# Sixteen expert steps of image 0 moved into image 1's scan, with one product of the scan written in place

**Profile.** One profiled execution on the slowest core, in us unless ns is written; L12 is line 12 of the kernel. 1 busy time (PEld: TensorE's weight loads), 2 busy tenths in 40 slices (PEclk: granted clock), 3 DMA queues, 4 the chain that ended last, 5 costly groups with the idle time before them and its releaser, 6 DMA issues.

```text
span 824.6 us, 6062 instructions; the slowest of 8 cores (818.3 to 824.6 us)
## 1 busy us (share of the span) xinstructions
PE 592.5 (72%) x1944; PEld 216.0 (26%) x1944; DVE 620.7 (75%) x528; ACT 373.4 (45%) x487; POOL 460.0 (56%) x261
## 2 busy tenths in 40 slices
PE   6856999826665565565898955666576666699998
PEld 2733443301111111111243311111111111244443
DVE  1598316969999899999449369999989999613443
ACT  4333647848473143332384549564243333053432
POOL 1594001218999977766206807999987767336000
PEclk9888999956677686676799966657656575699999
DMA  8000000143522662222003151542482222212422
GB/s 249 1 1 1 1 1 0 32 108 92 136 79 77 140 166 78 76 77 76 1 2 71 39 133 51 123 108 76 111 196 76 76 78 76 64 26 63 105 66 62
DMA packets 25265, 61.68 MB, mean 75 GB/s; under 512 B 3666, under 2 KB 4962, under 8 KB 25234
## 3 DMA queue, kind: packets, MB, share of 16 engines
q1 hardware_dynamic: 24370, 59.73, 28.6%
q10 hardware_dynamic: 864, 1.57, 1.0%
HBM read 47.07 MB, written 1.64 MB: 59 GB/s over the span
## 4 chain that ended last, share of the span: by engine, by line
PE 28%; DVE 25%; POOL 20%; issue 14%; DMA 6%; ACT 4%; SPq 1%; ACTq 0%; POOLq 0%; DVEq 0%
DVE arena L1364 13%; POOL arena L1570 11%; PE ps L873 6%; PE ps L861 5%; DMA arena<-arena 4%; DVE ps L1349 4%; POOL arena L1591 3%; ACT arena L1101 2%; PE ps L822 2%; POOL arena L1560 2%; PE ps L546 2%; PE ps L664 2%; POOL arena L1553 2%; PE ps L673 2%; POOL arena L1551 2%
## 5 line engine op out<-in xcount | busy, mean ns | idle before, releaser
L1570 POOL TENSOR_TENSOR arena<-arena 128x1024 f32<-128x1024 f32 x126 | 293.9, 2353 | 114.6 <-DVE arena L1364 110.4
L1364 DVE TENSOR_TENSOR_SCAN arena<-arena,ps 128x1024 f32<-128x1024 f32 x128 | 285.1, 2268 | 0.0
L1101 ACT ACTIVATE arena<-arena,a_neg 128x1024 f32<-128x1024 f32 x128 | 144.1, 1143 | 223.3 <-DVE arena L1364 163.4
L804 PE MATMUL ps<-arena,sum_w 128*64 128x512 f32 x512 | 194.3, 901 | 52.4 <-POOL arena L1570 48.6
L1349 DVE TENSOR_TENSOR ps<-arena,ps 128x1024 f32<-128x1024 f32 x128 | 149.5, 1213 | 17.9 <-DMA arena<-arena 17.9
L778 PE MATMUL ps<-parts,sel_bc 96*64 96x512 bf16 x256 | 57.4, 542 | 137.3 <-DVE ps L1349 136.7
L804 PEld LDWEIGHTS ps<-arena,sum_w 128*64 128x64 f32 x512 | 46.6, 193 | 161.2 <-issue 83.3
L1136 ACT ACTIVATE arena<-ps,vec 128x512 f32<-128x512 f32 x64 | 43.9, 687 | 87.4 <-PE ps L861 87.4
L1591 POOL TENSOR_TENSOR arena<-arena,w_head 128x512 f32<-128x512 f32 x32 | 46.9, 1466 | 61.4 <-ACT arena L1136 29.7
L873 PE MATMUL ps<-arena,w 128*128 128x512 f32 x128 | 66.6, 611 | 3.7 <-POOL arena L1591 3.7
L778 PEld LDWEIGHTS ps<-parts,sel_bc 96*64 96x64 bf16 x256 | 11.7, 130 | 217.9 <-DVE ps L1349 211.7
(11 more groups left out here) (159 smaller groups left out, 709.5 us busy)
## 6 DMA issues: line engine op xcount, KB each, us to landing
arena<-bc_dram SPq DMA_DIRECT2D x128, 256.0 KB, 4.0
arena<-arena SPq DMA_DIRECT2D x42, 256.0 KB, 3.8
w_head<-cw_dram SPq DMA_DIRECT2D x32, 256.0 KB, 3.6
arena<-arena ACTq DMA_DIRECT2D x6, 256.0 KB, 4.0
x_in<-in_x SPq DMA_DIRECT2D x2, 512.0 KB, 6.2
w<-in_W SPq DMA_DIRECT2D x1, 1024.0 KB
out<-y SPq DMA_DIRECT2D x4, 256.0 KB, 3.1
w_mamba<-in_mamba SPq DMA_DIRECT2D x1, 768.0 KB
```

The lines of the kernel that those rows point to most:

```text
L804: mm = pe.matmul(ps[CG * i:CG * i + CG, Y_BANK + hf, :], sum_w[:], half(hb[:, unit(k, i) % NHB, :], hf), start=False, stop=(pr == PAIRS_S ...
L1101: act.activation(da[:, unit(k, i) % NDA, :], dt[d][:, SPP * b + i, :], ACT.Exp, scale=a_neg[:, d, SPP * b + i, pr:pr + 1]).then_inc(da_rea ...
L1364: dve.tensor_tensor_scan(hb[:, n % NHB, :], da[:, n % NDA, :], u_banks(i), 0.0, ALU.mult, ALU.add).then_inc(h_scanned, 1)
L1570: pool.tensor_tensor(hb[:, n % NHB, :], hb[:, n % NHB, :], cb[:, k % NC, :], ALU.mult).then_inc(hc_ready, 1)
```

**Starting point.**

| Stretch of the span, us | What runs | PE busy | DVE busy | ACT busy | POOL busy | granted TensorE clock |
|---|---|---|---|---|---|---|
| 380 to 470 (90) | end of scan 0, gate, experts 0 to 15, convolutions of image 1 | 79.73 | 56.06 | 41.89 | 40.06 | 0.89 |
| 470 to 510 (40) | rest of image 1's x_proj and dt, first steps of its scan | 22.64 | 30.99 | 26.84 | 13.53 | 0.66 |
| 510 to 590 (80) | first half of image 1's scan | 50.72 | 80.00 | 43.40 | 79.14 | 0.67 |
| 590 to 685 (95) | second half of it | 63.06 | 92.63 | 30.70 | 70.75 | 0.63 |
| 725 to 824 (99) | the other expert steps | 96.35 | 33.42 | 41.88 | 20.47 | 0.98 |

**Task.**

```python
x = x + window_attention(ln2d(x)); x = x + mlp(ln2d(x))      # block 1
t = tokens(x)                                               # 1024 x 128
n = ln(ln(t))                                               # block 2: two Mamba directions
for d in (forward, backward):
    xs, z = split(n_d @ in_proj.T); xs = silu(conv4(xs))    # 256 inner channels
    dt, B, C = x_proj(xs); dt = softplus(dt @ dt_proj.T + b)
    h[l] = exp(dt * A) * h[l-1] + dt * B[l] * xs            # 16 states a channel
    y_d = (sum_s h * C + xs * D) * silu(z) @ out_proj.T
t = t + y_f + y_b + ln(t)
n = ln(t)                                                   # block 3: 8 experts, top 2
cw = top2(softmax(n @ gate_w + gate_b))
t = t + sum_e cw[:, e] * (gelu(n @ W1[e] + b1[e]) @ W2[e] + b2[e])
```

**Modification.** The 16 steps leave the stretch between the scans; each runs in one step of image 1's scan, from step 15 on, with one table load for Gelu before it and one back. They need two PSUM banks (4 and 5). These come from the scan of both images: the product of unit 1 is now made first, into U; the product of unit 0 is then written over B itself. So B of the next step can be spread only once unit 0's scan has read the bank, and the waits follow. The sync queue's order is changed a little: the second doubling of dt and u goes ahead of the load of C.

```diff
+E_SCAN, E_SLAG = 15, 2
-    order += experts(0, range(0, E_CUT), lag=EARLY_LAG) + [("project 1", 1, 0), ("conv 1", 1, 0)]
-    order += experts(0, range(E_CUT, EHALF), lag=EARLY_LAG)
-    order += [("summed", 0, j) for j in range(EHALF - EARLY_LAG, EHALF - 2)]
+    order += [("project 1", 1, 0), ("conv 1", 1, 0)]
...
+def in_scan(img, k):
+    return img == 1 and E_SCAN <= k < E_SCAN + EHALF
...
+        hx_scan = [a(0.5 * i, HALF) for i in range(NX)]
+        hx_late = [a(at, HALF) for at in (32, 32.5, 33, 33.5, 26, 26.5, 27, 27.5)]
+        H_BANK, S_BANK = 4, 5
...
         def u_banks(i):
-            return ps[:, U_BANK + HALVES * i:U_BANK + HALVES * i + HALVES, :].rearrange("p f t -> p (f t)")
+            at = (B_BANK, U_BANK)[i]
+            return ps[:, at:at + HALVES, :].rearrange("p f t -> p (f t)")
...
@@ sync: scan loop
                 for k in range(STEPS):
+                    for c in INPUTS_AT.get(k - 1, ()):
+                        double_second(sp, img, c)
                     if k + NC < STEPS:
                         c_load(img, k + NC)
-                    for c in INPUTS_AT.get(k - 1, ()):
-                        double_second(sp, img, c)
...
+                    if img and k == STEPS // 2 - 2:
+                        weights(0, range(NW))
+                    if in_scan(img, k) and (k - E_SCAN) % EBLK == 0 and k - E_SCAN >= EBLK:
+                        weights(0, [NW - 1 + (k - E_SCAN) // EBLK])
@@ tensor: spread
-                    pe.wait_ge(ub_ready, signal(ub_ready, img, SPP * k))
+                    pe.wait_ge(h_scanned, signal(h_scanned, img, SPP * (k - 1) + 1))
@@ tensor: scan
+                i = k - E_SCAN
+                if in_scan(img, k):
+                    hidden(0, i)
                 if k + 1 < STEPS:
                     spread(img, k + 1)
                 if k >= 1:
                     sum_states(img, k - 1)
+                if in_scan(img, k - E_SLAG):
+                    summed(0, i - E_SLAG)
@@ tensor: hidden
+                if img == 0 and 0 < i <= EHALF:
+                    pe.wait_ge(e_act, signal(e_act, 0, i))
@@ scalar: scan
+                if in_scan(img, k):
+                    act.preload_act_table_set("gelu_and_others")
+                    hidden(0, k - E_SCAN)
+                    tables()
@@ vector: product
-                else:
+                elif i:
                     dve.wait_ge(h_scanned, signal(h_scanned, img, unit(k - 1, i) + 1))
+                if i == 0:
+                    dve.wait_ge(ub_ready, signal(ub_ready, img, SPP * k + 1))
@@ vector: states
-                dve.wait_ge(ub_ready, signal(ub_ready, img, n + 1))
+                dve.wait_ge(ub_ready, signal(ub_ready, img, SPP * (k + 1) - i))
@@ vector: scan
+                    product(img, k, 1)
                     product(img, k, 0)
-                    product(img, k, 1)
...
                 if k == STEPS:
                     gated(img, DIRS * BLK - 1)
+                    if img:
+                        summed(0, EHALF - 1)
```

More of the change, by code:

```diff
@@ L51 @@
 LAG = 3
-E_CUT = 6
 NW = 3
 E_BESIDE = 2, 2, 2, 4, 2
-EARLY_LAG = 6
 NX = 8
@@ L114, in schedule @@
     order += [(st, img, 0) for st, img in between]
-    order += experts(0, range(0, E_CUT), lag=EARLY_LAG) + [("project 1", 1, 0), ("conv 1", 1, 0)]
-    order += experts(0, range(E_CUT, EHALF), lag=EARLY_LAG)
-    order += [("summed", 0, j) for j in range(EHALF - EARLY_LAG, EHALF - 2)]
+    order += [("project 1", 1, 0), ("conv 1", 1, 0)]
     for st in LAST:
         order += [(st, 1, 0)]
-        if st == "x_proj 0":
-            order += [("summed", 0, j) for j in range(EHALF - 2, EHALF)]
     order += [("scan", 1, k) for k in range(STEPS + 1)]
@@ L308, in build @@
         cwb = w_head[:].rearrange("p k c -> p (k c)")[:, 0:NW * HALF].rearrange("p (k t) -> p k t", k=NW)
-        hx = [a(at, HALF) for at in (32, 32.5, 33, 33.5, 26, 26.5, 27, 27.5)]
+        hx_scan = [a(0.5 * i, HALF) for i in range(NX)]
+        hx_late = [a(at, HALF) for at in (32, 32.5, 33, 33.5, 26, 26.5, 27, 27.5)]
         cwt = both_t[:]
@@ L325, in expert_bank, with sum_bank, hx @@
         def expert_bank(img, i):
-            return 1 + i % 4 if img else (1, 4)[i // EHALF] + i % 3
+            return 1 + i % 4 if img else H_BANK if i < EHALF else 4 + (i - EHALF) % 3
+        def sum_bank(img, i):
+            return S_BANK if img == 0 and i < EHALF else ACC[i // EHALF]
+        def hx(img, i):
+            return (hx_scan if img == 0 and i < EHALF else hx_late)[i % NX]
         cw_dram = nc.dram_tensor("cw_dram", [IMAGES, EXPERTS, N], F32, kind="Internal").ap()
@@ L507, in _ @@
                 for k in range(STEPS):
+                    for c in INPUTS_AT.get(k - 1, ()):
+                        double_second(sp, img, c)
                     if k + NC < STEPS:
                         c_load(img, k + NC)
-                    for c in INPUTS_AT.get(k - 1, ()):
-                        double_second(sp, img, c)
                     for c in INPUTS_AT.get(k, ()):
                         double_first(sp, img, c)
-                if img == 0:
-                    weights(0, range(EXPERTS))
-            weights(0, range(EXPERTS, EXPERTS * HALVES))
+                    if img and k == STEPS // 2 - 2:
+                        weights(0, range(NW))
+                    if in_scan(img, k) and (k - E_SCAN) % EBLK == 0 and k - E_SCAN >= EBLK:
+                        weights(0, [NW - 1 + (k - E_SCAN) // EBLK])
+            weights(0, range(NW + EXPERTS - 1, EXPERTS * HALVES))
             weights(1, range(NW - 1))
@@ L745, in stage @@
                             pe.wait_ge(cwt_ready, signal(cwt_ready, img))
-                            pe.wait_ge(e_act, signal(e_act, 0, EHALF))
                             if c == 3:
@@ L754, in stage @@
                             pe.wait_ge(sp_raw, signal(sp_raw, img, CHUNKS))
-                            if img:
-                                pe.wait_ge(moe_out, signal(moe_out, 0, 1))
                         pe.matmul(ps[:, dt_bank(img, d, c), :], dt_t[96:96 + RANK, d, b, :], half(dtr[d], hf)[96:96 + RANK, :],
@@ L854, in hidden @@
                     pe.wait_ge(e_act, signal(e_act, img))
+                elif img == 0 and i == 0:
+                    pe.wait_ge(xn_ready, signal(xn_ready, 1, HALVES))
                 elif img == 0 and i == EHALF:
@@ L858, in hidden @@
                     pe.wait_ge(y_summed, signal(y_summed, 1, STEPS))
-                if i >= (behind if img else EHALF * hf + behind):
+                if img == 0 and i == EHALF + 1:
+                    pe.wait_ge(moe_out, 1)
+                if img == 0 and 0 < i <= EHALF:
+                    pe.wait_ge(e_act, signal(e_act, 0, i))
+                elif i >= (behind if img else EHALF * hf + behind):
                     pe.wait_ge(e_act, signal(e_act, img, i - behind + 1))
@@ L870, in summed @@
                     rows = half_rows[hf]
-                    pe.matmul(ps[:, ACC[hf], :], b2_rep[rows, :], half(cwt, img)[rows, :], start=True, stop=False)
+                    pe.matmul(ps[:, sum_bank(img, j), :], b2_rep[rows, :], half(cwt, img)[rows, :], start=True, stop=False)
                 pe.wait_ge(e_weighted, signal(e_weighted, img, j + 1))
-                pe.matmul(ps[:, ACC[hf], :], w2[:, e, hbk, :], hx[j % NX], start=False,
+                pe.matmul(ps[:, sum_bank(img, j), :], w2[:, e, hbk, :], hx(img, j), start=False,
                           stop=(e + hbk == EXPERTS)).then_inc(e_summed, 1)
@@ L1135, in hidden @@
                     act.wait_ge(e_summed, signal(e_summed, img, i - NX + 1))
-                act.activation(hx[i % NX], ps[:, expert_bank(img, i), :], ACT.Gelu, bias=b1[:, e, hbk:hbk + 1]).then_inc(e_act, 1)
+                act.activation(hx(img, i), ps[:, expert_bank(img, i), :], ACT.Gelu, bias=b1[:, e, hbk:hbk + 1]).then_inc(e_act, 1)
             stages = {"constants": constants, "fold head": fold_head, "ln1 centered": ln1_centered, "ln1 rstd": ln1_rstd, "qk": qk,
@@ L1337, in product @@
                 d, b, pr = at_step(k)
-                if pr == 0 and i == 0:
+                if pr == 0 and i == SPP - 1:
                     for hf in range(HALVES):
                         dve.wait_ge(dup[hf], signal(dup[hf], img, DUPS * (BLK * d + b + 1)))
-                if i == 0:
+                if i == SPP - 1:
                     dve.wait_ge(b_psum, signal(b_psum, img, k + 1))
@@ L1359, in states @@
                         dve.wait_ge(bc_stored, signal(bc_stored, img, 16 * DIRS))
-                        if img:
-                            dve.wait_ge(e_summed, signal(e_summed, 0, EHALF))
-                dve.wait_ge(ub_ready, signal(ub_ready, img, n + 1))
+                dve.wait_ge(ub_ready, signal(ub_ready, img, SPP * (k + 1) - i))
                 dve.wait_ge(da_ready, signal(da_ready, img, n + 1))
@@ L1445, in hidden @@
                         dve.wait_ge(e_weighted, signal(e_weighted, img, i))
```

(8 more changed lines are left out.)

**Effect.** New time over old: 1.016, so slower.

The kernel after took 843.16 us (839.44 to 844.38, 4 runs), beside 829.29 us before (827.93 to 830.75, 4 runs): a ratio of 1.016, 95% interval 1.0119 to 1.02, so slower by about 14 us. The profiled execution took 844.31 us. Its cores' spans spread from 826.9 to 842.6 us, where before they lay between 818.3 and 824.6.

A forecast was written before the change was run, and what follows sets the result against it. It took the convolution chain slowed by expert steps to bound the stretch between scans, and VectorE the scan at 6.62 us a step. Terms -17.5 + 16 + 1.5 - 2 = -2 us gave about 826 us, range 814 to 840.

The forecast's parts named there:

- what is gained between the scans: Between the scans: convolutions end near 450 instead of 458 and x_proj's remainder follows at once; 19 us less 1.5, gain 17.5 us.
- The lower clock for which 1.5 us had been taken off: x_proj and dt between the scans: TensorE, no longer kept busy by the experts, probably gets the lower clock; 1.5 us off the gain.
- the price of a wait: VectorE in both scans: each new wait costs about 0.11 us, a step 0.33 us, 64 steps 21 us; 16 us lost after hiding.
- 5 us would vanish in waits: Middle of each scan: some 5 us of the 21 us chain cost disappears in waits VectorE already has there.
- 1.5 us for B arriving late: Scan steps with experts: TensorE gets two more fp32 products a step, so B comes late; 1.5 us lost.
- The named danger: Expert steps in the scan: TensorE staying at the lower clock needs 8.1 us against a 6.95 us step; 16 steps give about 845 us.
- room for the expert steps: In the scan: GpSimd idles 1.95 us a step, a weighing takes about 1.3; ScalarE has room for one Gelu and two table loads.
- the 2 us that a warmer TensorE was to give: At the scan's end: a warmer TensorE saves 2 us.

**Why the prediction missed.**

**The main cause.** Writing unit 0's product over B turns four independent VectorE instructions of a scan step into a chain, in which each but the last recurrence waits until its neighbour has finished; the step grows from 6.62 to 7.15 us, in all 64 steps of both images. With the in-place product alone put into the kernel before, that kernel took 3.29% longer, 27 us. With only the waits put in, on separate banks, it took 3.85% longer. The move of the experts brought most of that back (with their first load put early the kernel was only 0.61% slower than before, so about 22 us), and the late load took about 8 us away again: 1.6% slower in all.

**Right: what is gained between the scans.** Forecast was 17.5 us, from convolution taps that GpSimd no longer slows (6.58 us for three, against 3.93) and an idle of 10.97 us that goes. Measured from the last VectorE product of one scan to the first recurrence of the next, the stretch fell on the mean of eight cores from 99.9 to 80.9 us: 19.0 us. The lower clock for which 1.5 us had been taken off came (from 450 to 492 us of the span 0.82 to 0.88 was granted before and 0.66 to 0.72 after, with less work on TensorE), but the full 19 us was gained all the same.

**Wrong in size: the price of a wait.** The sum took each new wait between VectorE neighbours at 0.11 us, a step at 0.33 us and both scans at 16 us. The mechanism was right, the size was not: a step lost 0.53 us, and on the slowest core, core 3, the two scans lost 13.8 us and, without the stall told below, 13.7 us: 27.5 us. The 0.11 us came from instructions of 0.69 us that read and write SBUF, started 0.72 us apart when dependent and 0.61 us when not. In the scan, where products and recurrences pass their data through PSUM, three waits cost 0.33 + 0.20 us: 0.33 from the first product to the first recurrence, which holds two of them, and 0.20 from the recurrences to the next product. That is about 0.18 us each, two thirds more. Whether the memory, the length or the number of waits on one instruction makes the difference was not tried. This one term is 11.5 us short, and with it the sum would have been near 838 us. That 5 us would vanish in waits was right: VectorE's idle of 2.0 to 2.5 us in the middle of each scan is gone, and 31 steps of 0.53 us, less 2.4, make 14.0, near the measured 13.8.

The Trainium skill, "Perfetto Trace Analysis", section "DVE / Act Engine Instruction", says that the recorded end of such an instruction is the acknowledged write, and that the next may start fetching before it. The trace agrees: without a wait a recurrence started 0.08 us ahead of the recorded end of the products, with it 0.09 us behind. The Trainium skill, "VectorE: DVE Perf Modes", section "The DRAIN you can't avoid", reports that eight copies took the same time with a semaphore after each as with one at the end. This kernel differs, and the measurement decides: added waits alone cost 0.60 us a step (7.22 against 6.62).

**Missed: the late load.** The sum allowed 1.5 us for B arriving late behind TensorE's extra products, but had no term for the gate weights, whose store and load were put on the sync queue only at step 14 of image 1's scan. GpSimd works in order, so its idle of 12.06 us ahead of the first weighing passed to the state sums, to B and to VectorE: a stall of 0.7 to 8.4 us, depending on the core. The slowest core counts. On it TensorE's clock went with part of the stall: behind GpSimd's late product TensorE's sum, bias and two expert products took 9.19 us at 0.55 granted, against 4.96 us at 0.99 on the core with the shortest stall. With that load put ahead of the scan the stall was 0.33 to 0.38 us on every core and the kernel only 0.61% slower than before instead of 1.6%.

**The named danger did not set the pace.** The forecast feared TensorE at its lower clock in all 16 steps, with 8.1 us of work for a step. Apart from the stall just told this did not come: from 640 to 700 us of the span the granted clock was 0.86 to 0.91 on the eight cores after, where it had been 0.56 to 0.78 before, though TensorE had more products to do. Its busy time there grew on the mean of the cores from 36.6 to 42.8 us, which is 5.1 us for a step of 7.15. The windows of that stretch on the slowest core of each, core 5 of the kernel before and core 3 of the kernel after (length; busy us of PE, PEld, DVE, ACT, POOL, each with its count; clock, DMA share, GB/s):

```profile
640.00:700.00 60.00, 39.80 (x112) 10.54 (x112) 60.00 (x37) 21.12 (x19) 41.30 (x19) 0.61 0.31 79
```

```profile
640.00:700.00 60.00, 42.90 (x135) 13.24 (x136) 58.23 (x35) 47.90 (x45) 47.39 (x25) 0.89 0.36 94
```

GpSimd and ScalarE, too, had room for the expert steps, as forecast: ScalarE is busy 47.90 of 60 us, GpSimd 47.39. Of the 2 us that a warmer TensorE was to give at the scan's end about half is seen: from the last product of the scan to the end of the span core 3 took 2.5 us less, the eight cores on their mean 1.2 us less, from 3.5 less to 1.1 more.

**In place only where it is needed.** Separate banks in image 0's scan and in 13 steps of image 1's, with the expert steps left in the scan and the late load left in, gave a kernel 0.79% faster than before. So the move of the expert steps was worth making; what it paid for two PSUM banks was charged to 64 steps, where the 19 from step 13 of image 1's scan on were enough.

**What to carry to other kernels.**

When an engine is saturated, look at the overlap of its neighbouring instructions before making one depend on the next: the cost is small each time, but it is paid in every step, and a price read from other instructions need not carry over (0.11 us there, 0.18 us here). Free a buffer in place only in the steps that need it. And where work is moved into a saturated loop, start its first load long before: here GpSimd's 12.06 us of waiting passed down the chain to VectorE as up to 8.4 us, and on eight cores the worst of them sets the time.

**What was not expected of the hardware.**

- A wait for the neighbour on VectorE cost about 0.18 us between instructions of 1024 elements through PSUM, and 0.11 us between those of 512 elements in SBUF. Memory, length and the number of waits differ, and were not told apart.
- The same late load cost the cores from 0.7 to 8.4 us. On core 3 the first weight took 6.01 us to come, and the state sums behind it, at the lower TensorE clock, 3.68 us; on core 6 GpSimd could start 3.6 us after the load was issued, and the sums took 1.98 us.
- More work on TensorE in the scan came with a higher granted clock, 0.86 to 0.91 instead of 0.56 to 0.78, and on core 3 after spreading B took 0.62 us in places, where it had taken 1.06 on core 5 before, and the sums 1.89 instead of 3.62.
